# Five small VectorE operands of a transformer-and-expert kernel, moved from SBUF to PSUM

### What does this kernel compute?

```python
# 1: two reversible layers with LSH attention (8 heads, 4 hashes)
rot = einsum('bhsd,hrdk->bhrsk', qk, rots)
buckets = argmax(concatenate([rot, -rot], -1), -1)
order = argsort(buckets, axis=-1)         # chunks of 64 sorted tokens; each attends
...                                       # to its own chunk and the one before
attn = softmax(scores, axis=-1)
out = mean over the 4 hashes of attn @ v
...
# 2: attention without a softmax (linear), with batch norm and relu
# 3: product-key experts, 8 heads, 8 of 128 x 128 experts each
s, idx = top_k(sub_scores, 8)             # for both halves of the key
all_scores = s[:, :, 0, :, None] + s[:, :, 1, None, :]
all_idx = idx[:, :, 0, :, None] * 128 + idx[:, :, 1, None, :]
best_s, best_pos = top_k(all_scores, 8)
indices = take_along_axis(all_idx, best_pos, axis=-1)
x = gelu(einsum('nd,nhkd->nhk', q_tok, w_down[indices]))
out = einsum('nhk,nhkd->nd', x * softmax(best_s), w_up[indices])
```

### What was edited?

Five SBUF tensors go, and views of two PSUM banks take their place: `rot_max`, `inv_sum` and `seen` lie in `ps_tr`, `pair_i` and the best positions in `ps_pair[0]`. The best positions, bf16 before (`best_bf`), are now f32 (`best_f`). Each is one of the two inputs of a long VectorE operation: L1022 (128x1024), L1062 (128x1088), L1082 (128x1024), L1162 and L1164 (128x1280); the other input stays in SBUF. The same instructions run in the same order, with no wait added or taken away.

```diff
--- before.py
+++ after.py
@@ -161,7 +161,6 @@
         kT = sb("kT", [P, 2, SEQ])
         rot_side = sb("rot_side", [P, TILES, ORDERS, ROTS], BF16)
         rot_abs = sb("rot_abs", [P, TILES, ORDERS, ROTS])
-        rot_max = sb("rot_max", [P, ORDERS])
         rot_hit = sb("rot_hit", [P, ORDERS, ROTS], BF16)
         rot_won = sb("rot_won", [P, ORDERS, ROTS], BF16)
         bucket = sb("bucket", [P, ORDERS])
@@ -172,12 +171,10 @@
         probe = sb("probe", [3 * ORDERS, 1])
         reached = sb("reached", [3 * ORDERS, SEQ])
         own = sb("own", [P, TILES, ORDERS, CHUNKS])
-        seen = sb("seen", [P, TILES, ORDERS, CHUNKS])
         masked_v = sb("masked_v", [P, TILES, HEADS, HASHES * CHUNKS, VC])
         weights = sb("weights", [P, HEADS, TILES, SEQ])
         picked = sb("picked", [P, 2, TILES, HASHES * CHUNKS, VC])
         hashed = sb("hashed", [P, HEADS, TILES, HASHES, VC])
-        inv_sum = sb("inv_sum", [P, TILES * ORDERS])
 
         hashed_n = picked[:, :, :, :, :].rearrange("p a t c v -> p (a t c v)")[:, 0:TILES * ORDERS * DH].rearrange("p (n d) -> p n d", d=DH)
         attended = sb("attended", [P, TILES, P])
@@ -192,11 +189,9 @@
         half_i = sb("half_i", [P, TILES, HEADS, 2, TOPK], U32)
         half_f = sb("half_f", [P, TILES * HEADS, 2, TOPK])
         pair_s = sb("pair_s", [P, TILES * HEADS, CAND])
-        pair_i = sb("pair_i", [P, TILES * HEADS, CAND])
         best_s = sb("best_s", [P, TILES * HEADS, TOPK])
         best_p = sb("best_p", [P, TILES * HEADS, TOPK], U32)
         expert = sb("expert", [P, ROWS])
-        best_bf = sb("best_bf", [P, TILES * ROWS], BF16)
         shifted = sb("shifted", [P, TILES * HEADS, TOPK])
         exps = sb("exps", [P, TILES * HEADS, TOPK])
         exp_sum = sb("exp_sum", [P, TILES * HEADS])
@@ -231,6 +226,12 @@
         ps_tr = ctx.enter_context(nc.psum_tensor("ps_tr", [P, 512], F32))
         ps_wide = [ctx.enter_context(nc.psum_tensor(f"ps_wide{n}", [P, 1024], F32)) for n in range(2)]
         ps_pair = [ctx.enter_context(nc.psum_tensor(f"ps_pair{n}", [P, 512], F32)) for n in range(2)]
+
+        rot_max = ps_tr[:, 0:ORDERS]
+        inv_sum = ps_tr[:, TILES * ORDERS:2 * TILES * ORDERS]
+        seen = ps_tr[:, 2 * TILES * ORDERS:(2 + CHUNKS) * TILES * ORDERS].rearrange("p (t o c) -> p t o c", t=TILES, c=CHUNKS)
+        pair_i = ps_pair[0][:, 0:TILES * HEADS * CAND].rearrange("p (n c) -> p n c", c=CAND)
+        best_f = ps_pair[0][:, TILES * HEADS * CAND:TILES * (HEADS * CAND + ROWS)]
 
         def pv_bank(head, t):
             return ps_wide[head % 2][:, 512 * t:512 * t + 512]
@@ -1154,12 +1155,12 @@
                 for n in range(TILES * HEADS):
                     dve.max_index(best_p[:, n, :], best_s[:, n, :], pair_s[:, n, :])
                 dve.drain()
-                step(dve.tensor_copy(best_bf[:, :], best_p[:, :, :].rearrange("p n k -> p (n k)")))
+                step(dve.tensor_copy(best_f[:, :], best_p[:, :, :].rearrange("p n k -> p (n k)")))
 
             def mark(t):
 
                 n = slice(HEADS * t, HEADS * (t + 1))
-                step(dve.tensor_tensor(is_choice, best_bf[:, ROWS * t:ROWS * (t + 1)].unsqueeze(1).to_broadcast([P, CAND, ROWS]),
+                step(dve.tensor_tensor(is_choice, best_f[:, ROWS * t:ROWS * (t + 1)].unsqueeze(1).to_broadcast([P, CAND, ROWS]),
                                        cand[:, :, :], ALU.is_equal))
                 step(dve.tensor_tensor(choice.rearrange("p c (n k) -> p c n k", k=TOPK), is_choice.rearrange("p c (n k) -> p c n k", k=TOPK),
                                        pair_i[:, n, :].rearrange("p n c -> p c n").unsqueeze(3).to_broadcast([P, CAND, HEADS, TOPK]), ALU.mult))
```

### What does the profiler show before the change?

The page is one execution under the profiler, slowest core; times in us unless marked ns, Lnnn a source line. Parts: engine busy times, 40 slices in busy tenths (PEclk is TensorE's granted clock), DMA queues, the critical chain, the costliest instruction groups (busy, mean ns, idle before and its releaser), DMA issues.

```text
span 10817.0 us, 119189 instructions
## 1 busy us (share of the span) xinstructions
PE 6655.2 (62%) x20045; PEld 3835.0 (35%) x20045; DVE 8313.6 (77%) x41122; ACT 3857.7 (36%) x10956; POOL 8117.7 (75%) x8325
## 2 busy tenths in 40 slices
PE   4566666665666666666666666666566666666663
PEld 3333333333333333333333333333333333333331
DVE  6777787787787777877877778778778777787783
ACT  1333333333333333333333333333333333333332
POOL 6777777777777777777777777777777777777777
PEclk6777777777777777777777777777777777777776
DMA  7333333333333333333333333333333333333333
GB/s 102 102 104 104 104 103 103 104 103 103 103 104 103 103 103 104 103 103 104 103 103 103 104 103 102 103 104 103 103 103 103 103 103 103 104 102 103 103 103 98
DMA packets 431579, 1115.07 MB, mean 103 GB/s; under 512 B 137297, under 2 KB 165458, under 8 KB 430162
## 3 DMA queue, kind: packets, MB, share of 16 engines
q0 software_dynamic: 397312, 1082.66, 36.1%
q1 hardware_dynamic: 31250, 25.97, 0.7%
q10 hardware_dynamic: 2496, 2.10, 0.1%
HBM read 1093.54 MB, written 16.65 MB: 103 GB/s over the span
## 4 chain that ended last, share of the span: by engine, by line
POOL 53%; issue 19%; DVE 18%; PE 7%; DMA 2%; DVEq 1%; ACT 0%; POOLq 0%; ACTq 0%; PEldq 0%
POOL ring L410 52%; DVE half_i L1129 5%; DVE half_s L1124 3%; PE ps_mix L627 2%; DMA ring<-table,x_index 2%; DVE best_p L1155 1%; DVE expert L1168 1%; DVE ring L1200 1%; POOL ring L397 1%; DVE masked_v L1164 1%; DVE best_s L1149 1%; PE ps_pair L602 1%; PE ps_pair L605 1%; PE ps_wide L618 1%; PE ps_wide L508 1%
## 5 line engine op out<-in xcount | busy, mean ns | idle before, releaser
L410 POOL DMA_INDIRECT ring<-table,x_index x8192 | 7988.4, 975 | 2639.7 <-issue 2492.1
L627 PE MATMUL ps_mix<-ring,cst 128*128 128x512 f32 x4096 | 2434.9, 753 | 794.0 <-ACT ring L807 793.9
L807 ACT ACTIVATE ring<-ring,value 128x128 f32<-128x128 f32 x8192 | 2452.5, 388 | 588.2 <-DVE value L1207 588.2
L1200 DVE SCALAR_TENSOR_TENSOR ring<-ring,x_expert 128x128 f32<-128x128 f32 x8192 | 1837.2, 285 | 1066.6 <-DMA ring<-table,x_index 1061.8
L627 PEld LDWEIGHTS ps_mix<-ring,cst 128*128 128x128 f32 x4096 | 985.2, 249 | 2040.6 <-issue 1156.7
L549 PE MATMUL ps_wide<-masked_v,weights 128*128 128x272 f32 x4096 | 1006.3, 400 | 27.6 <-DVE picked L1072 23.5
L469 PE MATMUL ps_tr<-cst,xhat 128*128 128x128 f32 x512 | 147.4, 382 | 1343.4 <-DVE xhat L964 1343.3
L549 PEld LDWEIGHTS ps_wide<-masked_v,weights 128*128 128x128 f32 x4096 | 758.8, 190 | 290.6 <-DVE picked L1072 117.9
L1200 DVE DVE_READ_ACCUMULATOR ring<-ring,x_expert 128x1 f32 x8192 | 653.9, 80 | 0.0
L469 PEld LDWEIGHTS ps_tr<-cst,xhat 128*128 128x128 f32 x512 | 65.4, 177 | 1479.0 <-DVE xhat L964 1470.4
L1076 DVE TENSOR_REDUCE hashed<-picked 128x136 f32<-128x544 f32 x512 | 548.3, 1071 | 46.7
(11 more groups left out here) (202 smaller groups left out, 10401.3 us busy)
## 6 DMA issues: line engine op xcount, KB each, us to landing
ring<-table,x_index POOLq DMA_INDIRECT x8192, 2.9
out<-out_rows SPq DMA_DIRECT2D x128, 64.0 KB, 2.6
emb_rows<-emb_all SPq DMA_DIRECT2D x63, 128.0 KB, 2.6
emb_all<-ring SPq DMA_DIRECT2D x7, 1024.0 KB, 20.6
ring<-emb,ids_col POOLq DMA_INDIRECT x126, 13.1
w_sb<-w ACTq DMA_DIRECT2D x2, 512.0 KB, 4.7
emb_all<-ring SPq DMA_DIRECT2D x1, 896.0 KB, 10.9
masked_v<-wq ACTq DMA_DIRECT2D x1, 512.0 KB, 8.1
```

The costliest lines, as they stand in the source:

```text
L410: pool.indirect_dma_start(out=ring[:, g % RING, s, :, :].rearrange("p a d -> p (a d)"), out_offset=None, in_=table, in_offset=bass.Indirec ...
L627: mm = pe.matmul(ps_mix[:, :, :], ident, ring[:, g % RING, 4 * n:4 * n + 4, 1, :], start=(first and n == 0), stop=(g % (GROUPS // TILES) = ...
L807: ins = act.activation(ring[:, g % RING, s, 1, :], ring[:, g % RING, s, 1, :], ACT.Copy, scale=value[:, g % RING, s:s + 1])
L1200: ins = dve.scalar_tensor_tensor(row, row, 1.0, x_expert[:, t, :], ALU.mult, ALU.mult, accum_out=dot[:, g % 2, s:s + 1])
```

### How long did it take before?

| | |
|---|---|
| time, 3 runs | 10809.09, 10836.75, 10838.76 us |
| profiled execution: time, span | 10818.83 us, 10817.0 us |
| PE, PEld busy | 6655.2 us (62%), 3835.0 us (35%) |
| DVE busy | 8313.6 us (77%) |
| ACT busy | 3857.7 us (36%) |
| POOL busy | 8117.7 us (75%) |
| chain that ended last | POOL 53%, issue 19%, DVE 18%, PE 7%, DMA 2% |
| granted TensorE clock | 0.747 |

### What did the forecast say?

GpSimd's 8192 expert gathers were taken to set the pace. Per batch, 2.1 us given back less 0.67 us of added VectorE time, times 64, made 92 us less: 10745 us, range 10680 to 10825.

### What happened to the run time?

Change in run time: -1.3%.

The changed kernel took 10697.72 us (median of 4 runs, 10693.72 to 10702.13) against 10837.76 us of the kernel before: ratio 0.9872, 95% interval 0.9858 to 0.9885, so 140 us or 1.3% faster. Run again, the two took 10701.24 and 10815.63 us, ratio 0.9894 (0.9877 to 0.991): the changed kernel repeats within 4 us, the kernel before differs by 22 us between the two comparisons, for which no trace here gives the reason.

What follows compares the result with a forecast made beforehand.

Steps and rivals of the forecast that it cites:

- the mechanism: Gathers beside VectorE operations with two SBUF operands look held until those end; with one operand in PSUM, 0.95 us expected.
- Step 1: Loop of about 167 us per batch: gather time before the sixth group's landing counts in full, VectorE time behind it too.
- Step 2: Gathers ahead of the landing: three give back 1.97 us, smaller delays 0.4, less 0.3, so 2.1 us a batch.
- The deduction: 0.3 us a batch taken off for gathers that now run into the untouched rot_won and dot products.
- Step 3: First tile's L1162 in the tail: 1.49 us with an f32 operand instead of 0.82, so +0.67 us a batch.

### Why was the prediction right?

The prediction was faster by 92 us, 10745 us in a range of 10680 to 10825; it came out at 10697.72 us, 140 us faster, and 118 us between the two profiled executions. The direction, the mechanism and the price were right; the sum was too small, and one term of the outcome, TensorE's clock, was not in it.

**The main cause.** GpSimd's gathers set the pace: 8192 of them, back to back, and only 140.3 us of waiting for the next batch's index. A gather that comes to its index while VectorE runs one of the five long operations with both operands in SBUF stands until that operation ends, and ends 0.82 us after it. In the kernel before, the five held gathers for 176.4 us; with one operand in PSUM they held them for none, and the gathers' busy time fell from 7988.4 to 7810.4 us. Of these 178.0 us, 59.4 came back as waiting for the index, and 118 us were kept. That it is the place and not the format was shown by one run: with the best positions left as f32 but put into SBUF, the comparison of the marks (128x1280) took about 1.49 us as from PSUM, the gather beside it went from 0.95 to 2.17 us (1.21 us of holding on average), and the kernel from 10701 to 10797.8 us.

The Trainium skill has a rule that fits, in its page "SBUF — State Buffer", section "Who interferes with whom": a VectorE instruction with two SBUF inputs contends with a GpSimd instruction that reads SBUF, because its second input comes through an interface that both share, and one with at most one SBUF input outside the two-port modes does not contend. The traces agree: gathers were held by 1.21 us on average at one mark from SBUF, and took 0.95 us undisturbed beside the same mark from PSUM. Single-input reductions of 1.0 to 2.3 us held none in the kernel before. For a DMA that GpSimd issues, the same section infers that a tensor_tensor does not stall it; the 1.21 us, measured on indirect DMAs, say otherwise.

**Step 1, gather time ahead of the sixth group's landing counts in full, and VectorE time behind it.** A batch has 128 gathers in 8 groups of 16; the landing of the sixth group releases VectorE's last stretch of work before the next index. The gathers' half was right: from the first to the 97th gather a batch went from 123.15 to 120.87 us, 2.28 us, and with 0.43 us more behind it the whole batch went from 165.76 to 163.91 us. VectorE's half is right as a path, but two runs that shortened that stretch did not end sooner (below).

**Step 2, 2.1 us a batch given back.** This term was mis-sized, mildly. It was built from three gathers of one batch and a guess for the rest, and took off 0.3 us for gathers that would run into operations not touched. All five together gave 176.4 / 64 = 2.8 us; of that about 0.5 us lies behind the landing, where GpSimd waits anyway, and 2.2 us ahead of it. That 1.97 + 0.4 = 2.37 us came near this is in part luck: the rotation hits were put at 0.74 us a batch from one gather and gave 0.37, as they held only 49 gathers in 64 batches, while L1164 and the masked values were put at 0.4 and gave 0.56. The deduction did not come: all other excess came to 86.9 us before and 85.4 us after. It is no fiction, though. With the first tile's mark shortened, the untouched `rot_won` held a gather in 61 of 64 batches, 27.3 us in all. Whether such a collision occurs hangs on a phase of tenths of a microsecond.

**Step 3, the price of 0.67 us.** Right in size. On two bf16 operands the first tile's mark (the comparison, 128x1280) took 0.82 us, with one in f32 1.49 us, from PSUM and from SBUF alike, so the price is the format's, not the place's. With the cast ahead of it, 0.23 us before and 0.29 us now, and what else lies by it, the stretch from the first maximum of `top_halves` to the index grew by 0.77 us. The best positions moved alone made the kernel 37 us slower (10853.0 against 10816.46 us), which is this price (0.83 us a batch behind the landing) less a smaller gain ahead of it (0.39 us). The Trainium skill's page "VectorE: DVE Perf Modes", section "Rules for kernel authors", counts on twice the speed for a tensor_tensor of dense bf16 operands in SBUF and on the plain one with a PSUM source; 0.82 and 1.49 us, a factor of 1.8, agree.

**What the prediction did not have: TensorE's clock.** The stretch behind the landing grew by 0.43 us, not 0.77, because 8 matmuls that VectorE waits for in it took 4.52 instead of 4.83 us, at a mean granted clock of 0.797 instead of 0.755 (both between the two levels of 1.2 and 2.4 GHz, half and full). That is 0.3 us a batch, some 20 of the 118 us. The sum by measured terms: -2.28 + 0.66 + 0.11 - 0.32 = -1.83 us a batch, times 64 = -117 us, against 117.8 us of span.

**What was missed in the reading.** The prediction counts the mark's 0.67 us in full, 43 us in all, so a kernel that leaves this price out should end sooner by about that much. Two runs tried: with bf16 in SBUF for both tiles the kernel took 10701.37 us, with bf16 in SBUF for the first tile alone 10698.64 us, against 10701.24 us. Each did shorten the path from the mark to the index by 0.67 us. Each got it back elsewhere: held gathers (0.55 us at the second tile's mark in the one, 0.43 us at `rot_won` in the other) and slower matmuls (4.72 us at a clock of 0.762 and 5.08 us at 0.707). All three ended on a batch of 163.8 to 163.9 us.

**What sets the 8 matmuls' time.** In each of the 62 inner batches of every trace the granted clock rises once while they run, from half to full (1.2 to 2.4 GHz), and their time follows the moment of that rise: 3.60 us plus half of the time from their start to the rise (correlation 1.000 in each trace). In the kernel before, the rise came 1.0 to 3.7 us after their start (5th to 95th percentile of the batches), and batches took 164.7 to 166.9 us. In the changed kernel it came at 1.4 to 2.1 us, with bf16 for both tiles at 2.1 to 2.4 us, with bf16 for the first tile alone at 2.8 to 3.2 us, and batches of all three took 163.7 to 164.3 us. So where the rest of the batch is shorter, the rise comes later after the matmuls' start and they take longer: 0.2 us a batch with bf16 for both tiles and 0.5 us with bf16 for the first tile alone. That the rise does not come forward with a shorter batch is read from these moments; no run set the clock.

**What stays open.** Why the rise keeps its place in the batch in these three kernels and wanders in the others: the moments show that it does, but no run here set the clock by itself. And the kernel before took 10837.76 us in one comparison and 10816 us in the others, so that the gain was 140 us in the first and 114 us when both were run again; no trace of an execution at 10837 us was taken.

### What carries over to other kernels?

Where GpSimd's indirect DMAs set the pace, look in the timeline for gathers longer than the median and at what VectorE runs when they begin; each long operation with two SBUF operands is a possible hold (here up to 1.21 us on average at an operation of 1.49 us), and one operand in PSUM removed it here at no cost in VectorE's time, except where the move also took a bf16 operand to f32. Price the parts of such a change one by one: here one part by itself was a loss of 37 us inside a gain of 118. And sum per batch up to the last release, not over the trace: a third of the gathers' gain, 59 of 178 us, only made GpSimd wait longer. Total times alone can mislead between variants: here the moment at which TensorE's clock rose moved the batch by 0.3 to 0.5 us, 20 to 35 us in all.

### What did the runs show of the hardware?

- A held gather ended 0.82 us after the VectorE operation (0.814 to 0.822 us from the 10th to the 90th percentile, in every kernel where the five held gathers), whichever of the five it was.
- A gather that comes to its index within about 0.13 us of the operation's start was not held: the third and fourth L1062 of the kernel before, 1.3 us long and back to back with the second, began together with a gather (within 0.01 us) and left it at 3 ns over 0.943 us on average. That such a gather comes to its index 0.12 to 0.13 us later is an estimate, worked out from the 0.943 us and the 0.82 us. So four long operations in a row cost 0.26 us a batch, and one alone (L1082) 0.75 us.
- With the large operand in PSUM and the small one in SBUF it is the same as the other way round: the 322 gathers that came to their index while L1072 ran (128x272, large operand in PSUM) took 3 ns over 0.943 us on average, and none was held.
- A 128x1280 operation with one f32 operand took 1.49 us from PSUM and from SBUF.
- The same 8 matmuls took from 4.1 to 5.8 us in one trace, in step with the granted clock (correlation -0.998 over the batches of the kernel before): 3.60 us plus half of the time until the clock rose from half to full.
